# Half-size tiles and a GpSimd product in the weight quantiser, and weight blocks cast ahead

## The edit

Quantiser tiles are cut to 128 x 1024, in a ring of five load buffers and three quotient buffers, loaded up to two tiles ahead. The quotient product is done by GpSimd, two small scale operations are merged into one, and all transposes are issued from ScalarE's queue. K and V take three half tiles a step; attention takes one half tile where it took a whole one. The four square weights are cast to bf16 in DRAM (`wbf`) during the layernorm, three blocks a layernorm tile, and later loaded from there by SyncE's queue.

```diff
-    qb = [at("qb%d" % i, [128, D], BF16, o=KA0 + i * D * 2) for i in range(2)]
-    qquot = [at("qquot%d" % i, [128, D], BF16, o=KA0 + (2 + i) * D * 2)
-             for i in range(2)]
+    HT = D // 2
+    qb = [at("qb%d" % i, [128, HT], BF16, o=KA0 + i * HT * 2)
+          for i in range(5)]
+    qquot = [at("qquot%d" % i, [128, HT], BF16, o=KA0 + (5 + i) * HT * 2)
+             for i in range(3)]
     qpt = qquot
+    assert KA0 + 8 * HT * 2 <= W0
...
+    wcst = [at("wcst%d" % i, [128, D], BF16, o=W0 + 14 * D * 2 + i * D * 2)
+            for i in range(2)]
...
+    prep_srcs = [Wq_d, Wk_d, Wv_d, Wo_d]
...
+    def prep_step(k=1):
...
+        for _ in range(k):
+            i = prep_state["i"]
+            if i >= 4 * DB:
+                return
+            prep_state["i"] = i + 1
+            w, t = i // DB, i % DB
+            par = i % 2
+            tl = P.dma("pool", "dwc%d" % par,
+                       (lambda e, w=w, t=t, par=par: e.dma_start(
+                           out=wcst[par][:, :],
+                           in_=prep_srcs[w][t * 128:(t + 1) * 128, :])),
+                       deps=[prep_last[par]])
+            ts_ = P.dma("sync", "dws%d" % par,
+                        (lambda e, i=i, par=par: e.dma_start(
+                            out=wbf[i * 128:(i + 1) * 128, :],
+                            in_=wcst[par][:, :])), deps=[tl])
+            prep_last[par] = ts_
+            prep_w_done[w] = ts_
...
         tk = P.dma("act", "dt%d" % par, tp, deps=[t8])
         xn_free[par] = tk
         xbar_toks.append(tk)
+        prep_step(3)
+
+    while prep_state["i"] < 4 * DB:
+        prep_step(1)
...
-        tk = P.dma("pool", "dw%d" % (k % 2), (lambda e, k=k: e.dma_start(
+        tk = P.dma("sync", "dw%d" % (k % 2), (lambda e, k=k: e.dma_start(
             out=Wsb[:, k * D:(k + 1) * D],
-            in_=Wq_d[k * 128:(k + 1) * 128, :])),
-            deps=(p1_done if k < 2 else ()))
+            in_=wbf[k * 128:(k + 1) * 128, :])),
+            deps=((p1_done + [prep_w_done[0]]) if k < 2 else
+                  (prep_last if k >= DB - 2 else ())))
         wq_loads.append(tk)
...
-        N_GU = 2 * FFH // 128
-        N_WP = DB * (FFH // D)
+        N_GU = 2 * (2 * FFH // 128)
+        N_WP = 2 * DB * (FFH // D)
...
         def _load(self, i):
             par = i % 2
+            sl = i % 5
...
             self.load_tok[i] = P.dma(
                 "pool", "dga%d" % par,
-                (lambda e, srcap=srcap, par=par:
-                 e.dma_start(out=qb[par][:, :], in_=srcap)),
-                deps=self.buf_free[par])
+                (lambda e, srcap=srcap, sl=sl:
+                 e.dma_start(out=qb[sl][:, :], in_=srcap)),
+                deps=self.buf_free[sl])
             self.last["dga%d" % par] = self.load_tok[i]
 
...
+            sl = i % 5
+            qs = i % 3
+            b = qb[sl]
+            ng = HT // 64
+            for j in (i, i + 1, i + 2):
+                if j < self.n and j not in self.load_tok:
+                    self._load(j)
...
-            t2 = P.op("dve", (lambda e, par=par: e.tensor_scalar(
-                qgc[par][:, 0:ng], qgs[par][:, 0:ng], 1.0 / 64, None,
-                AL.mult)), deps=[t1])
-            t3 = P.op("dve", (lambda e, par=par: e.tensor_scalar(
-                qgs[par][:, 0:ng], qgc[par][:, 0:ng], 1e-8, None, AL.max)),
-                deps=[t2])
+            t23 = P.op("dve", (lambda e, par=par: e.tensor_scalar(
+                qgc[par][:, 0:ng], qgs[par][:, 0:ng], 1.0 / 64, 1e-8,
+                AL.mult, AL.max)), deps=[t1])
             t4 = P.op("dve", (lambda e, par=par: e.reciprocal(
-                qgr[par][:, 0:ng], qgs[par][:, 0:ng])), deps=[t3])
+                qgr[par][:, 0:ng], qgc[par][:, 0:ng])),
+                deps=[t23, self.t5_tok.get(i - 2)])
             self.t5_tok[i] = P.op(
-                "dve", (lambda e, b=b, par=par: e.tensor_tensor(
-                    qquot[par][:, :].rearrange("p (g s) -> p g s", s=64),
+                "pool", (lambda e, b=b, par=par, qs=qs: e.tensor_tensor(
+                    qquot[qs][:, :].rearrange("p (g s) -> p g s", s=64),
                     b[:, :].rearrange("p (g s) -> p g s", s=64),
                     qgr[par][:, 0:ng].unsqueeze(2).broadcast_to(
                         [128, ng, 64]),
-                    AL.mult)), deps=[t4, self.qpt_st[par]])
+                    AL.mult)), deps=[t4, self.qpt_st[qs]], sem="pl")
...
             self.chain[par] = [t8]
-            tq_eng, tq_sem = (("act", "dqt0") if par == 0
-                              else ("sync", "dqt1"))
+            tq_eng, tq_sem = ("act", "dqt%d" % par)
             tp = P.dma(tq_eng, tq_sem,
-                       (lambda e, b=b, par=par: e.dma_start(
-                           out=qpt[par][:, :].rearrange(
-                               "p (k r) -> p k r", k=DB),
+                       (lambda e, b=b, qs=qs: e.dma_start(
+                           out=qpt[qs][:, :].rearrange(
+                               "p (k r) -> p k r", k=DB // 2),
                            in_=b[:, :], transpose=True)),
-                       deps=[t8, self.qpt_st[par]])
+                       deps=[t8, self.qpt_st[qs]])
             self.last[tq_sem] = tp
-            self.buf_free[par] = [tp]
+            self.buf_free[sl] = [tp]
...
-            self.qpt_st[par] = ts_
+            self.qpt_st[qs] = ts_
             self.last["dqs%d" % par] = ts_
-            if i + 2 < self.n:
+            if i + 2 < self.n and (i + 2) not in self.load_tok:
                 self._load(i + 2)
...
-            feeder.step(1)
...
-            feeder.step(1)
...
             out=Wsb[:, k * D:(k + 1) * D],
-            in_=Wo_d[k * 128:(k + 1) * 128, :])),
-            deps=([p5_done] if k < 2 else ()))
+            in_=wbf[(3 * DB + k) * 128:(3 * DB + k + 1) * 128, :])),
+            deps=([p5_done, prep_w_done[3]] if k < 2 else ()))
         wo_loads.append(tk)
```

More of the change, by code:

```diff
@@ L100, in build_nc @@
     kd_ = "ExternalOutput" if dbg else "Internal"
+    wbf = nc.dram_tensor("wbf", [4 * D, D], BF16, kind=kd_).ap()
     kdram = nc.dram_tensor("kdram", [128, NH * T], BF16, kind=kd_).ap()
@@ L180, in build_nc @@
              for i in range(2)]
-    qb = [at("qb%d" % i, [128, D], BF16, o=KA0 + i * D * 2) for i in range(2)]
-    qquot = [at("qquot%d" % i, [128, D], BF16, o=KA0 + (2 + i) * D * 2)
-             for i in range(2)]
+    HT = D // 2
[3 more added lines that the diff above has]
+             for i in range(3)]
     qpt = qquot
+    assert KA0 + 8 * HT * 2 <= W0
     QG0 = TOP0 + 2 * 1024 * 2
-    qgs = [at("qgs%d" % i, [128, D // 64], F32, o=QG0 + i * 128)
+    qgs = [at("qgs%d" % i, [128, HT // 64], F32, o=QG0 + i * 64)
            for i in range(2)]
-    qgc = [at("qgc%d" % i, [128, D // 64], BF16, o=QG0 + 256 + i * 64)
+    qgc = [at("qgc%d" % i, [128, HT // 64], BF16, o=QG0 + 128 + i * 32)
            for i in range(2)]
-    qgr = [at("qgr%d" % i, [128, D // 64], F32, o=QG0 + 384 + i * 128)
+    qgr = [at("qgr%d" % i, [128, HT // 64], F32, o=QG0 + 192 + i * 64)
            for i in range(2)]
-    assert QG0 + 640 <= SB
+    assert QG0 + 320 <= SB
+    wcst = [at("wcst%d" % i, [128, D], BF16, o=W0 + 14 * D * 2 + i * D * 2)
+            for i in range(2)]
     o = W0
@@ L252, in build_nc @@
     bvbo_done = [t for t in bank_dep if t]
+    prep_srcs = [Wq_d, Wk_d, Wv_d, Wo_d]
+    prep_last = [None, None]
+    prep_w_done = {}
+    prep_state = {"i": 0}
+    def prep_step(k=1):
[17 more added lines that the diff above has]
+            prep_w_done[w] = ts_
     n_tiles = NT + NCH
@@ L350, in __init__ @@
             self.load_tok = {}
-            self.buf_free = {0: [qbig_done], 1: [qbig_done2]}
+            self.buf_free = [[qbig_done] if i % 2 == 0 else [qbig_done2]
+                             for i in range(5)]
             self.chain = {0: [qbig_done], 1: [qbig_done2]}
-            self.qpt_st = [qbig_done, qbig_done2]
+            self.qpt_st = [qbig_done, qbig_done2, qbig_done]
             self.t5_tok = {}
@@ L358, in _load @@
             par = i % 2
+            sl = i % 5
             if i < self.N_GU:
-                srcap = wgu_d[i * 128:(i + 1) * 128, :]
-            else:
-                t, sub = (i - self.N_GU) // (FFH // D), (i - self.N_GU) % (FFH // D)
-                srcap = wp_d[t * 128:(t + 1) * 128, sub * D:(sub + 1) * D]
+                rb, hf = i // 2, i % 2
+                srcap = wgu_d[rb * 128:(rb + 1) * 128,
+                              hf * HT:(hf + 1) * HT]
+            else:
+                j = i - self.N_GU
+                t, sub, hf = j // 8, (j % 8) // 2, j % 2
+                srcap = wp_d[t * 128:(t + 1) * 128,
+                             sub * D + hf * HT:sub * D + (hf + 1) * HT]
             self.load_tok[i] = P.dma(
                 "pool", "dga%d" % par,
-                (lambda e, srcap=srcap, par=par:
-                 e.dma_start(out=qb[par][:, :], in_=srcap)),
```

(74 more changed lines are left out.)

## The program it belongs to

```python
def ternary_quant(w_fp32, g=64):
    w = w_fp32.astype(bfloat16)
    w_g = w.reshape(-1, g)
    scale = clip(mean(abs(w_g), -1, keepdims=True), 1e-8, None)
    q = clip(round(w_g / scale), -1, 1)
    return (q * scale).reshape(w.shape)

xn = layernorm(x)
attn = causal_attention(xn @ Wq + bq, xn @ Wk + bk, xn @ Wv + bv) @ Wo + bo
gate, up = split(xn @ ternary_quant(w_gate_up).T)      # w_gate_up: 16384 x 2048
ffn = rms_norm(silu(gate) * up) @ ternary_quant(w_proj).T   # w_proj: 2048 x 8192
out = x + attn + ffn
```

## Where the time went without the edit

| | before |
|---|---|
| time, median of 2 runs | 7430.23 us (7386.3 to 7474.15) |
| the profiled execution's own time | 7408.37 us |
| its span on the slowest core | 7406.8 us |
| PE busy | 3054.9 us (41%) |
| VectorE busy | 2442.3 us (33%) |
| ScalarE busy | 493.1 us (7%) |
| GpSimd busy | 273.9 us (4%) |

### One profiled run, no edit

How to read it: one execution, slowest core, us unless ns; L and a number is a source line. 1 busy time by engine, 2 the same in 40 slices (tenths; PEclk the granted TensorE clock), 3 DMA queues, 4 the chain that set the end, 5 groups by cost and what they waited for, 6 DMA issues and landing times.

```text
span 7406.8 us, 33683 instructions; the slowest of 8 cores (7318.3 to 7406.8 us)
## 1 busy us (share of the span) xinstructions
PE 3054.9 (41%) x11224; PEld 1115.7 (15%) x11224; DVE 2442.3 (33%) x2247; ACT 493.1 (7%) x560; POOL 273.9 (4%) x524
## 2 busy tenths in 40 slices
PE   0342111221233422322322232226787766777766
PEld 0110000000111100000000000002233322233222
DVE  5124444444344444444444444441101100111100
ACT  2100000000000001111111111110000000000000
POOL 0000000000000000000000000000001000011000
PEclk9975666565666655665666566656789999899999
DMA  5443333333533343333333333333222255323355
GB/s 157 94 80 76 81 74 75 80 76 74 102 81 80 80 95 73 72 74 74 72 73 74 75 70 72 67 65 85 98 95 102 104 188 194 122 102 102 119 194 181
DMA packets 767648, 713.31 MB, mean 96 GB/s; under 512 B 632179, under 2 KB 640500, under 8 KB 760308
## 3 DMA queue, kind: packets, MB, share of 16 engines
q0 software_dynamic: 74880, 276.86, 17.0%
q1 hardware_dynamic: 406134, 237.15, 10.9%
q10 hardware_dynamic: 286464, 197.16, 9.3%
HBM read 597.82 MB, written 134.22 MB: 99 GB/s over the span
## 4 chain that ended last, share of the span: by engine, by line
DMA 35%; DVE 32%; PE 24%; issue 5%; ACT 2%; DVEq 1%; ACTq 1%; POOLq 0%; SPq 0%; POOL 0%
DMA qb<-wgu 11%; DMA qquot<-qb 9%; PE PS L789 7%; PE PS L794 7%; DMA wpT<-wptdram 6%; DVE qgs L377 6%; DVE qb L411 6%; DVE qquot L391 6%; DMA qb<-wp 5%; PE PS L874 4%; DVE qb L408 3%; PE PS L722 2%; DVE qquot L405 2%; DVE qb L402 2%; PE PS L324 2%
## 5 line engine op out<-in xcount | busy, mean ns | idle before, releaser
L377 DVE TENSOR_REDUCE qgs<-qb 128x32 f32<-128x2048 bf16 x192 | 438.8, 2285 | 2211.9 <-DMA qb<-wgu 1581.0
L789 PE MATMUL PS<-XT_own,wT 128*128 128x512 bf16 x2048 | 843.2, 412 | 31.6 <-DVE ost L904 17.0
L794 PE MATMUL PS<-XT_own,wT 128*128 128x512 bf16 x2048 | 840.0, 410 | 0.0
L643 PE MATMUL PS<-Pt,onc 128*1 128x512 bf16 x512 | 198.9, 479 | 1542.9 <-ACT Pt L631 1542.7
L874 PE MATMUL PS<-wpT,Hbig 128*128 128x512 bf16 x2048 | 506.4, 393 | 273.1 <-DMA wpT<-wptdram 238.2
L809 DVE TENSOR_TENSOR Hbig<-silu_sb,PS 128x512 bf16<-128x512 bf16 x128 | 88.0, 688 | 1194.7 <-ACT silu_sb L805 1194.7
L391 DVE TENSOR_TENSOR qquot<-qb,qgr 128x2048 bf16<-128x2048 bf16 x192 | 440.1, 2292 | 34.5 <-DVE qgr L388 34.3
L411 DVE TENSOR_TENSOR qb<-qb,qgs 128x2048 bf16<-128x2048 bf16 x192 | 440.1, 2292 | 20.4 <-DVE qb L408 0.5
L490 PE MATMUL PS<-XT_own,Wsb 128*128 128x512 bf16 x512 | 146.0, 456 | 559.8 <-ACT kvst L501 499.7
L490 PE MATMUL PS<-XT_oth,Wsb 128*128 128x512 bf16 x512 | 144.3, 452 | 534.1 <-ACT kvst L501 534.1
L874 PEld LDWEIGHTS PS<-wpT,Hbig 128*128 128x128 bf16 x2048 | 189.0, 100 | 590.1 <-issue 419.8
(11 more groups left out here) (70 smaller groups left out, 2310.4 us busy)
## 6 DMA issues: line engine op xcount, KB each, us to landing
wT<-wgqt POOLq DMA_DIRECT2D x256, 512.0 KB, 4.3
wpT<-wptdram ACTq DMA_DIRECT2D x256, 512.0 KB, 3.3
qb<-wgu POOLq DMA_DIRECT2D x128, 512.0 KB, 6.6
wgqt<-qquot SPq DMA_DIRECT2D x128, 512.0 KB, 2.8
qb<-wp POOLq DMA_DIRECT2D x64, 512.0 KB, 6.7
wptdram<-qquot SPq DMA_DIRECT2D x64, 512.0 KB, 3.8
Xf<-x_kv SPq DMA_DIRECT2D x16, 1024.0 KB, 5.1
Xf<-x_q SPq DMA_DIRECT2D x8, 1024.0 KB, 5.2
```

The lines of the kernel that those rows point to most:

```text
L377: t1 = P.op("dve", (lambda e, b=b, par=par: e.tensor_reduce(qgs[par][:, 0:ng], b[:, :].rearrange("p (g s) -> p g s", s=64), AX.X, AL.add, ...
L643: e.matmul(PS[0:1, 3072 + rh * 512:3072 + rh * 512 + WQ], onc[:, :], Pt[ppar][:, rh * 512:rh * 512 + WQ], start=st, stop=sp)
L789: e.matmul(PS[:, (gb + rh) * 512:(gb + rh) * 512 + w], wT[par * 2][:, k * 128:(k + 1) * 128], XT_own[:, k * TQ + scol0 + rh * 512: k * TQ ...
L794: ii = e.matmul(PS[:, (2 + rh) * 512:(2 + rh) * 512 + w], wT[par * 2 + 1][:, k * 128:(k + 1) * 128], XT_own[:, k * TQ + scol0 + rh * 512: ...
```

## On the chip

Run time went down by 18.2%.

| | before | after |
|---|---|---|
| time, median | 7433.01 us (10 runs) | 6093.58 us (11 runs, 6030.47 to 6241.4) |
| span of the profiled execution, slowest core | 7406.8 us | 6054.2 us |
| VectorE busy | 2442.3 us (33%) | 2732.5 us (45%) |
| GpSimd busy | 273.9 us (4%) | 1130.8 us (19%) |

The ratio is 0.8178, with a 95% interval of 0.813 to 0.8227: 18% faster. The profiled execution of the changed kernel took 6055.54 us.

The account below looks back on a forecast made before the run. The quantiser's two-buffer ring was taken to set the pace. From 7430 us, K (384), V (226), attention (1183) and weight loads (116) came off and casting added 195: 5716 us, predicted as 5715 us, range 5350 to 6300.

Parts of the forecast that it names:

- The main cause of the gain: Quantiser: with two buffers each load waits for the transpose two tiles before, 187 waits adding up to 4262.5 us.
- The sum: Whole kernel: 7430 less 384 (K), 226 (V), 1183 (attention), plus 195 (casting), less 116 (weight loads), giving 5716 us.
- matmuls and activations: Attention: with a tail they were to lead after the change, at 59 us a head.
- 13 us tail: Attention: added to the 59 us of each head, making 16 x 72 = 1150 us, 1183 less.
- the pace of a half tile: Quantiser in K and V: some 5.3 us a half tile, giving K 1018 us and V 509 us.
- The estimate: Quantiser: three quotient buffers (product, signs, transpose, store) should hold a half tile at some 5.3 us.
- 3.9 us a half tile: Quantiser: VectorE's need for a half tile once the 2292 ns product has moved to GpSimd.
- A stage of 440 us: Layernorm with the casting of 64 weight blocks: about 440 us, 195 more than before.
- The terms for the casts and stores: Layernorm: DMA time for each of 64 weight blocks, 3.2 us a cast load and perhaps 1.6 us its store.
- the four weight loads: Loads of the square weights: from 57 us for the one shown to perhaps 28 us each, 116 less in all.
- The way to a slower kernel: Quantiser: a GpSimd product of about 10 us holds each half tile at 11.5 us, kernel 7663 us; slower had chance 0.03.

## Looking back

### Why the prediction was right in its direction and near in its time

The forecast was 5715 us with a range of 5350 to 6300; 6093.58 us came, 378 us above the forecast and inside the range.

**The main cause of the gain was named rightly: in the old ring a load stands behind the transpose of the tile two before it, and in the long ring VectorE no longer waits for loads.** With the rest of the change in place and only the old ring restored (two load and two quotient buffers, nothing loaded two tiles ahead), the kernel took 9319.88 us (one run), and a half tile 14.9 us in the K stage; with the long ring it takes 6.4 us. VectorE's waits for loads fell from 1581.0 + 630.9 us to 162.4 us. Of the ring it is the load buffers and the loading ahead that count: with all buffers and loads one tile ahead in place of two the kernel took 6731.92 us, with two quotient buffers in place of three 6149.69 us, against 6055.54 us. What the smaller tile is worth by itself stays open, since no run has whole tiles in the long ring; in the old ring two half tiles took longer than a whole one.

**Attention came out near its forecast by another way than the one forecast.** The sum put the greatest gain, 1183 us, on attention, since it has 96 half tiles in place of 96 whole ones, and took matmuls and activations (59 us a head) and a 13 us tail to lead there: 1150 us. It took 972 us, 178 us less. The runs show that the quantiser still leads: with two half tiles at every step attention took 1622 us, 6.8 us more for each half tile added to a head. A head of 61 us is then six half tiles of 6.5 us, 39 us, and some 22 us in which VectorE does the division of the softmax and waits for it; the matmuls and activations run beside the half tiles. VectorE's two largest waits during attention:

```profile
DVE rs_rcp L729 <- PE PS L697: 128.1, 16, 9.7
DVE Obig L746 <- ACT rc_sb L741: 81.9, 16, 5.1
```

The first is for the sums of the softmax, the second for their reciprocals; both belong to the end of a head, and VectorE waited for no load. So it makes no difference where the half tiles stand: with two at every step K and V took 649 us less, and the three stages together 2872 us against 2871.

**The step that was off is the pace of a half tile: 5.3 us were forecast, 6.4 came in K and 6.9 in V.** This put K 214 us and V 158 us above the sum (1232 against 1018, 667 against 509). The estimate, with no row behind it, took the three quotient buffers for the limit and VectorE for an engine with room, at 3.9 us a half tile once the product had gone to GpSimd. With two quotient buffers K took 1301 us where three gave 1232, so they are not the limit. VectorE is, busy 1090.31/192 = 5.7 us a half tile. The product did leave VectorE, but while GpSimd computes it (1.89 us), the comparison with 0.5 on VectorE stands still and takes 2.01 in place of 0.43 us. Without that stretch the operations of a half tile sum to 4.4 us, still above 3.9, since the small ones do not halve with the tile (the scale operation took 0.18 us at both sizes), and to 4.9 us with the gaps between them: by these rows it is the stretch that puts the pace above 5.3. With the product put back on VectorE the comparison took 431 ns, K, V and attention the same 2871 us in sum, and the kernel 6070.37 us: the move paid for itself with nothing left over. The Trainium skill, SBUF — State Buffer, section "SBUF: two separate sides", says that a port pair shared by VectorE and GpSimd is an exclusive lock between a GpSimd operation and a VectorE operation that runs in a two-port mode or, where the GpSimd operation reads SBUF, has two inputs in SBUF, and that the first to start holds it for its whole instruction; the trace agrees, with a comparison that ends 0.29 us after the product.

**The casting ahead was rightly counted as a loss, and its size was too small.** A stage of 440 us was forecast, 618 came. The terms for the casts and stores nearly held; the one left out is what the traffic does to the transposing DMAs. Queues by packets, MB and share of the 16 engines' time, first of the kernel before, over its layernorm (0 to 245 us):

```profile
q1 hardware_dynamic: 4326, 25.30, 31.6%
q10 hardware_dynamic: 49920, 12.59, 22.7%
```

then of the changed kernel, over its layernorm with the casting (0 to 618 us):

```profile
q0 software_dynamic: 9216, 33.56, 35.5%
q1 hardware_dynamic: 13542, 58.86, 31.3%
q10 hardware_dynamic: 49920, 12.59, 27.2%
```

The casting loads (q0) took 0.355 x 618 = 219 us, where 64 x 3.2 = 205 were forecast. The input loads and the stores (q1) took 193 us, 116 us more than the 77 us before; 64 x 1.6 = 102 us were forecast for the stores. The transposes (q10) took 168 us in place of 56 for the same packets and bytes, 54 ns a packet in place of 18 (168 x 16/49920 us): 112 us that the forecast did not have. The DMA engines were idle for 6% of the stage, 37 us. These four, 14 + 14 + 112 + 37 us, make up the 178 us to within rounding. Why a transpose's packet takes longer beside other traffic is not shown. The casts pass through two staging buffers, and no run has more of them; with the DMA engines at a share of 0.94, more could have gained those 37 us at most, unless the packets themselves became shorter. With the casting left out the profiled execution took 5778.29 us in place of 6055.54, 277 us less: the layernorm went back to 245 us, and the four weight loads gave back only 85 us (they had been forecast at 28 us each from the cast weights, and took 36 to 43). The Trainium skill, DMA: Bandwidth & Descriptors, section "Rules for kernel authors", says that DMAs from different issuing engines run on the same 16 DMA engines and gain no bandwidth by being spread; the trace agrees as to the engines, the shares of the three queues adding up to 94.0%, the DMA share of the stage; no run here spreads the same traffic in another way.

**The errors partly cancelled, and that is luck.** By the profiled executions K and V came out 372 us above the sum, the layernorm 178 us above and the four loads about 35 us above, attention 178 us below and the rest of the kernel 45 us below, 24 us of it in the output projection (115 us at a granted clock of 0.98 in place of 139 us at 0.80). The way to a slower kernel, a GpSimd product of 10 us, was far off: it took 1.89 us.

### What to carry to other kernels

When no engine is busy most of the time and a load waits for the last step of an earlier tile, put the load on buffers of its own and issue it early enough that its latency is covered; judge it by the waits of the engine that computes, not by those of the load. Here smaller tiles without that made the row of latencies longer, not shorter. Work moved to GpSimd frees VectorE only if VectorE's operations at that moment can run beside it: look at the neighbours' durations in the timeline, not at the moved operation alone. Before moving DMA traffic to another stage, look at that stage's DMA share: 0.54 of 245 us left room for 113 us, and the casts and stores came to 335 (219 + 116).

### What the runs showed of the hardware that was not expected

- A VectorE comparison of 128 x 1024 bf16 values takes 0.43 us alone and 2.01 us beside a GpSimd product, the two-input subtraction 0.69 and 2.71 us. A scale operation on only 128 x 16 values took 1.50 us in place of 0.18 when it started 0.42 us after a product (at 1249.23 us). A reduction that lay wholly inside a product took its usual 1.22 us (at 934.43 us).
- The GpSimd product of 128 x 1024 bf16 values takes 1.89 us, the same on VectorE 1.225 us.
- Packets of transposing DMAs took 18 ns in the layernorm of before, and 54 ns beside casting loads and stores, with the DMA engines at a share of 0.94.
